# GpSimd's 272 row gathers written out, indexed from the id matrix, without a bounds register

### Which function is being tuned?

```python
e = jnp.stack([tbl_0[ids[:, 0]], tbl_1[ids[:, 1]], ..., tbl_25[ids[:, 25]]], axis=1)
all_vecs = jnp.concatenate([dense_proj[:, None, :], e], axis=1)          # 2048 x 27 x 128
interactions = jnp.einsum('bnd,bmd->bnm', all_vecs, all_vecs)
rows, cols = np.triu_indices(27, k=1)
z = jnp.concatenate([dense_proj, interactions[:, rows, cols]], axis=1)   # 2048 x 479
h = jnp.concatenate([z, dense_proj], axis=1)                             # 2048 x 607
h = jnp.maximum(h @ W_top1 + b_top1, 0.0)                                # 512
h = jnp.maximum(h @ W_top2 + b_top2, 0.0)                                # 256
y = h @ W_top3                                                           # 1
```

### What was edited?

GpSimd's loop is written out for all 16 tiles, each gather reads its row numbers straight from `ids_all`, and the gathers are given no bounds (`bounds_check`, which put `TABLE_ROWS[f] - 1` into a register ahead of each gather). VectorE's 14 copies of row numbers, the tile `gather_ids` and its semaphore are gone. GpSimd's waits for the transposes stay as they were, now with constants.

```diff
-            def gather_tile(i, s, first):
-                t = i * 2 + s
-                if first:
+            def gather_tile(t):
+                s = t % 2
+                if t == 0:
                     pool.wait_ge(s_ids, 16)
-                else:
-                    pool.wait_ge(s_gids, t - 1)
                 for g, (n0, step, count) in enumerate(GROUPS):
-                    if not first:
-                        pool.wait_ge(s_t, t * NGROUPS + (g + 1 - 2 * NGROUPS))
+                    if t >= 2:
+                        pool.wait_ge(s_t, (t - 2) * NGROUPS + g + 1)
                         pool.sem_inc(s_refill, 1)
                     for j in range(count):
                         f = n0 + j * step - 1
-                        index = ids_all[:, t, f:f + 1] if first else gather_ids[:, s, f:f + 1]
                         pool.indirect_dma_start(
                             out=gathered[:, s, SLOT_OF_GROUP[g] + j, :], out_offset=None, in_=tables[f][:, :],
-                            in_offset=bass.IndirectOffsetOnAxis(ap=index, axis=0),
-                            bounds_check=TABLE_ROWS[f] - 1, oob_is_err=False).then_inc(s_gath[s][g], 16)
-            for s in range(2):
-                gather_tile(0, s, True)
-            with pool.Fori(1, PAIRS) as i:
-                for s in range(2):
-                    gather_tile(i, s, False)
+                            in_offset=bass.IndirectOffsetOnAxis(ap=ids_all[:, t, f:f + 1], axis=0)).then_inc(s_gath[s][g], 16)
+            for t in range(TILES):
+                gather_tile(t)
...
-            def copy_indices(i, s):
...
-                nc.vector.tensor_copy(gather_ids[:, s, :], src).then_inc(s_gids, 1)
...
-                    if step in ("group10", "group14") and not last:
-
-                        copy_indices(i + 1, 0 if step == "group10" else 1)
```

More of the change, by code:

```diff
@@ L121, in dlrm_tower @@
         ids_spread = sb("ids_spread", [P, 2, NSEL, P], f16)
-        gather_ids = sb("gather_ids", [P, 2, FEATURES], i32)
         gathered = sb("gathered", [P, 2, NGATHER, D])
@@ L175, in dlrm_tower @@
         s_refill = sem("s_refill")
-        s_gids = sem("s_gids")
         s_gath = [[sem(f"s_gath{s}_{g}") for g in range(NGROUPS)] for s in range(2)]
```

### Where does the old version spend its time?

The page is one execution under the profiler, slowest core; times in us unless marked ns, Lnnn a source line. Parts: engine busy times, 40 slices in busy tenths (PEclk is TensorE's granted clock), DMA queues, the critical chain, the costliest instruction groups (busy, mean ns, idle before and its releaser), DMA issues.

```text
span 410.9 us, 15013 instructions
## 1 busy us (share of the span) xinstructions
PE 336.8 (82%) x6083; PEld 310.3 (76%) x6083; DVE 233.4 (57%) x491; ACT 162.5 (40%) x284; POOL 299.0 (73%) x287
## 2 busy tenths in 40 slices
PE   0289558994899976899899976899799999994877
PEld 0279448983789865899699865899689988993766
DVE  2589447844467535575667534575659467744120
ACT  3265424543234443244444443244324553543322
POOL 5878777877777777777777777777777777777220
PEclk9999967997799989799999989799989999997789
DMA  7899422232132312313232312313232312211110
GB/s 193 253 262 220 118 54 63 70 110 53 47 74 61 109 51 55 85 46 110 52 65 67 107 51 57 83 46 110 54 61 73 103 51 59 78 52 53 28 21 2
DMA packets 17427, 33.98 MB, mean 83 GB/s; under 512 B 6192, under 2 KB 10126, under 8 KB 17258
## 3 DMA queue, kind: packets, MB, share of 16 engines
q0 software_dynamic: 8960, 17.91, 16.9%
q1 hardware_dynamic: 7803, 12.86, 12.0%
q10 hardware_dynamic: 622, 2.59, 2.3%
HBM read 30.19 MB, written 0.05 MB: 74 GB/s over the span
## 4 chain that ended last, share of the span: by engine, by line
POOL 37%; PE 25%; issue 21%; DMA 7%; DVE 5%; ACT 2%; POOLq 2%; SPq 1%; DVEq 0%; ACTq 0%
POOL gathered L318 37%; PE bank_m L377 8%; PE bank_g L490 4%; PE bank_m L392 4%; DMA products<-in_tbl 3%; PE bank_m L401 3%; PE bank_t L473 2%; DVE onehot L700 2%; DMA gathered<-in_tbl,gather_ids 2%; PE bank_m L385 1%; DMA ids_scratch<-packed 1%; DVE vecs L716 1%; POOLq L318 1%; DVE table_lo L689 1%; PE bank_m L456 1%
## 5 line engine op out<-in xcount | busy, mean ns | idle before, releaser
L318 POOL DMA_INDIRECT gathered<-in_tbl,gather_ids x238 | 250.8, 1054 | 72.5 <-issue 71.3
L377 PE MATMUL bank_m<-onehot,table_hi 125*128 125x256 f32 x576 | 150.1, 298 | 22.3 <-DVE onehot L700 13.2
L377 PE MATMUL bank_m<-onehot,table_lo 125*128 125x256 f32 x576 | 146.4, 292 | 1.0 <-issue 1.0
L700 DVE TENSOR_SCALAR onehot<-ids_spread,row_number 125x512 fp32r<-125x512 f16 (+1 forms) x320 | 131.4, 468 | 23.2 <-PE bank_m L377 18.7
L377 PEld LDWEIGHTS bank_m<-onehot,table_hi 125*128 125x128 f32 x576 | 115.9, 201 | 24.4 <-issue 23.5
L377 PEld LDWEIGHTS bank_m<-onehot,table_lo 125*128 125x128 f32 x576 | 116.2, 202 | 0.0
L518 ACT ACTIVATE vecs<-bank_m 128x256 f32<-128x256 f32 x72 | 44.7, 728 | 96.2 <-PE bank_m L377 96.2
L750 DVE COPY products<-bank_g 26x416 f32<-26x416 f32 x64 | 37.6, 588 | 61.3 <-PE bank_g L490 60.8
L716 DVE COPY vecs<-bank_t 128x512 f32<-128x512 f32 (+2 forms) x40 | 41.5, 1038 | 51.7 <-PE bank_t L473 51.2
L473 PE MATMUL bank_t<-ident,gathered 128*128 128x128 f32 x272 | 45.8, 293 | 26.8 <-DMA gathered<-in_tbl,gather_ids 17.1
L490 PEld LDWEIGHTS bank_g<-vecs 128*26 128x26 f32 x4096 | 45.8, 106 | 26.2 <-issue 22.7
(11 more groups left out here) (45 smaller groups left out, 184.4 us busy)
## 6 DMA issues: line engine op xcount, KB each, us to landing
ids_spread<-ids_scratch SPq DMA_DIRECT2D x8, 576.0 KB
gathered<-in_tbl,gather_ids POOLq DMA_INDIRECT x238
products<-in_tbl SPq DMA_DIRECT2D x6, 448.0 KB
products<-in_tbl ACTq DMA_DIRECT2D x3, 448.0 KB
vecs<-in_r_dense_proj ACTq DMA_DIRECT2D x1, 1024.0 KB, 11.9
packed<-products SPq DMA_DIRECT2D x7, 128.0 KB
packed<-products SPq DMA_DIRECT2D x7, 90.0 KB
gathered<-in_tbl,ids_all POOLq DMA_INDIRECT x34
```

Source lines behind the costliest of these rows:

```text
L318: pool.indirect_dma_start(out=gathered[:, s, SLOT_OF_GROUP[g] + j, :], out_offset=None, in_=tables[f][:, :], in_offset=bass.IndirectOffset ...
L377: last = nc.tensor.matmul(bank_of(i, f"table{k}")[:, 0:COLS], part[0:SEL_P, k, c * D:(c + 1) * D], onehot[0:SEL_P, c, h, :], start=part is ...
L700: nc.vector.tensor_scalar(onehot[0:SEL_P, c, 0:n, :].rearrange("p k (s b) -> p k s b", s=2), ids_spread[0:SEL_P, :, k:k + n, :].rearrange( ...
```

### How fast was the old version?

| | before |
|---|---|
| time, median of 3 runs | 418.06 us (413.22 to 421.04) |
| the profiled execution's span | 410.9 us |
| TensorE (PE) busy | 336.8 us, 82% |
| GpSimd (POOL) busy | 299.0 us, 73% |
| VectorE (DVE) busy | 233.4 us, 57% |
| ScalarE (ACT) busy | 162.5 us, 40% |
| chain that ended last | POOL 37%, PE 25%, issue 21%, DMA 7% |
| queue of the gathers | 8,960 packets, 17.91 MB, 16.9% of 16 engines' span |

### Did it help?

New time over old: 0.968, so faster.

The changed kernel takes 403.42 us (median of 3 runs, 402.52 to 404.34) where the kernel before took 418.06 us (413.22 to 421.04): a ratio of 0.968, with a 95% interval of 0.963 to 0.974. It is faster by 3.2%. The profiled execution spans 401.6 us, 9.3 us less than the one of before.

A forecast was written before the change was run, and what follows sets the result against it. The prediction took GpSimd's stream of gathers to bound the kernel. Dropping the bound comparison would take 272 x 0.03 = 8 us off it, loop, copies and hidden register move nothing: 410 us expected, between 390 and 421.

The forecast's parts named there:

- GpSimd's gathers set the pace.: GpSimd's stream: 34 gathers of 1.36 us make a 46 us iteration; TensorE waits 14.3 us for gathers in five waits.
- The loop and VectorE's copies of row numbers cost nothing now.: GpSimd's gathers: written-out ones from ids_all and looped ones from gather_ids both run at 1.00 + 0.30 us.
- The register move hides in the 0.30 us of idle.: Before each GpSimd gather: idle stays 0.30 us with a wait, increment or branch in it, so the move hides there too.
- The gather without its bound saves 0.02 to 0.05 us; 272 x 0.03 = 8 us.: GpSimd's gather without its bound comparison: a guess off 1.00 us each, 8 us off the stream, all on the path.
- With much less on GpSimd TensorE would set the end at about 390 us.: If up to 68 us left GpSimd's stream, TensorE would give back only 17 us of waits, some 25 with the clock.
- the premise, that the idle time hangs on the move: Idle before each gather: if it hung on the register move, 272 x up to 0.25 = 68 us would leave GpSimd's stream.
- the 8 us given there to the clock: TensorE: some of the clock lost in its waits comes back too, raising 17 us to some 25 us.
- Fetching the written-out code might stall GpSimd by 0.1 us a gather.: Strongest way to a slower end: fetching 272 written-out gathers, 238 x 0.1 = 24 us, to about 442 us; slower by over 2%: 0.06.

### Why was the prediction right, and where it was off?

The forecast was 410 us, between 390 and 421, with a change within 2% held a little likelier (0.49) than a gain over 2% (0.45). The time came to 403.42 us beside 418.06, a gain of 3.2%: in the range, but 6.6 us under the forecast, and the less favoured of the two.

The kernel got faster mainly because each of GpSimd's 272 gathers takes 0.944 us without a bound where it took 0.997 us with one, if VectorE leaves it undisturbed, and because these gathers, one after the other with 0.30 us between them, set the pace. With the bounds alone taken out the kernel took 410.69 us beside 418.41 us, and on a second chip 405.19 beside 415.11 us; with the written-out code and the direct row numbers but with bounds it took 417.01 us beside 418.41, no difference that can be measured (a ratio of 0.993 to 1.002). So the bounds alone are worth 8 to 10 of the 14 us.

Point by point:

- *GpSimd's gathers set the pace.* Right. The last gather started 12.7 us earlier, and TensorE's waits for gathers between 100 and 390 us went from 14.3 to 3.8 us.
- *The loop and VectorE's copies of row numbers cost nothing now.* Right for the kernel before, as the 417.01 us show. One row was misread: the gather at 134.88 us, taken for the one at the loop's edge, stands in the middle of a tile. The edges in that stretch are at 104.37 and 150.47 us, and the idle there is 0.30 us too, so the conclusion holds. The timeline of POOL, kernel before:

```profile
104.37 1.00 POOL L318 DMA_INDIRECT gathered<-in_tbl,gather_ids  x1 [0.30 <-issue]
...
150.47 1.00 POOL L318 DMA_INDIRECT gathered<-in_tbl,gather_ids  x1 [0.30 <-issue]
```

- *What that step left out: the copies begin to cost once the gathers are shorter.* A copy stands in VectorE's order behind stores that wait on TensorE. In the kernel before, the closest copy was done 0.9 us ahead of GpSimd; with the bounds alone out GpSimd, now quicker, got to one wait first and sat idle for 2.02 us in one execution and 0.91 us in another. Beside the changed kernel at 400.95 us, the kernel with the bounds alone out took 405.19 us, and the changed kernel with the copies put back 404.86 us. By these medians doing without the copies is worth about 4 of the 14 us, and only together with the bounds' removal. The intervals of the ratios are too wide to fix the 4, and the waits seen account for 1.7 and 0.6 us of it; the rest is open.
- *The register move hides in the 0.30 us of idle.* Right: the idle time is 0.30 us in all the kernels, with the move and without it. Only at the first gather, which waited for the ids, does something show: it started 0.92 us after VectorE's first use of the ids in both kernels with bounds and 0.27 us after it in every trace without.
- *The gather without its bound saves 0.02 to 0.05 us; 272 x 0.03 = 8 us.* This term was too small. An undisturbed gather saves 0.997 - 0.944 = 0.053 us, and the mean of all 272 went from 1.079 to 1.035 us, 0.044 us less: 12 us. It was a guess that no row priced, so that the time fell in the range rests in part on luck. The 8 us forecast for the stream were 12.7 us, the 0.7 us of the first gather among them.
- *With much less on GpSimd TensorE would set the end at about 390 us.* With one gather of 17 per tile left out, 20 us off GpSimd's stream, the kernel took 391.95 us; with two left out 393.55 us, and in neither did TensorE wait for a gather between 100 and 390 us. The floor is where it was put, though the premise, that the idle time hangs on the move, was not met, and the 8 us given there to the clock were worked out from no row.
- *Fetching the written-out code might stall GpSimd by 0.1 us a gather.* It does not: undisturbed gathers take 0.94 + 0.30 us, with the loop and without it.

The Trainium skill, "DMA: Bandwidth & Descriptors", section "SWDGE vs HWDGE vs iDMA", says that for a DMA issued from GpSimd the descriptors are computed in software on GpSimd's own cores. The traces agree as far as they go: what the bound cost stood in GpSimd's busy time, 0.997 against 0.944 us. Whether it was the read of the register, the comparison or something else in there no run tells.

### What carries over to other kernels?

Where one engine's stream of many equal instructions sets the pace, price a single one with and without each option: 0.044 us in the mean of 272 was most of a gain of 3.2%. A loop edge between two such instructions may cost nothing, as the idle time there beside that of its neighbours tells before anything is changed; that a register write ahead of each cost nothing only the kernel without it could tell. When the pacing engine gets quicker, look again at every handshake that it passed freely; here a copy of 0.2 us behind other work, with 0.9 us to spare before, became a wait of up to 2 us, and once the stream of gathers was 20 us shorter still, shortening it further gained nothing, as TensorE was the limit.

### What did the runs show of the hardware that was not expected?

Gathers take longer beside VectorE's building of the one-hot matrices. Leave out the first 34 and count a gather as beside a one-hot build when the two overlap for over a quarter of the gather. In the changed kernel 135 gathers were beside none and took 0.944 us in the mean, 0.954 us at most, whether or not VectorE copied something meanwhile; 103 were beside builds and took 1.113 us, most of those that were lengthened 1.14 to 1.28 us. In the kernel before it was 0.998 us for 144 and 1.140 us for 94. The timeline of DVE in the changed kernel shows the builds that belong to the gathers at 57.15 and 58.70 us, which took 1.25 and 1.28 us:

```profile
56.55 3.31 DVE L691 TENSOR_SCALAR onehot<-ids_spread,row_number 125x512 fp32r<-125x512 f16 x8
```

This is an overlap seen in the traces; no run took the one-hot builds away. It is also why the mean saving (0.044 us) is less than that of an undisturbed gather (0.053 us): more gathers lay beside builds, and lost more there. The Trainium skill, "SBUF — State Buffer", section "Who interferes with whom", says that VectorE and GpSimd share a pair of SBUF ports, that a `tensor_scalar` can run in a mode that takes the pair for a whole instruction, and that a VectorE instruction with two SBUF inputs hinders GpSimd only where GpSimd reads SBUF. The subtractions for `packed_lo` have two SBUF inputs, and a gather reads its row numbers from SBUF; four gathers of the changed kernel lay beside such subtractions alone and took 0.945 us in the mean, so no hindrance shows there. That the one-hot builds run in such a mode no run here shows.
